# Maxima and sums over the keys by VectorE in 32x32 block transposes, in place of TensorE's transposes

## The chip, the cores and the metric

The kernel runs on the 8 cores of one Trainium2 chip, the same program on each core with its own slice of the batch. The metric is the device time of the slowest core in microseconds (us); the median of several runs is what versions are compared by. The engines of a core are TensorE (PE in the profile; its weight loads are PEld), VectorE (DVE), ScalarE (ACT), GpSimd (POOL) and SyncE (SP), which issues most DMAs. Each works through its own queue in order, and they wait for each other on semaphores.

## What the kernel computes

Each core has one batch element: x is 1024 tokens by 512 features.

```python
xn = layernorm(x)                                  # no gain, no bias
q, k, v = xn @ Wq.T, xn @ Wk.T, xn @ Wv.T          # 512 x 512 weights
weights = softmax(q @ k.T / sqrt(512), axis=-1)    # 1024 x 1024
s = weights @ v
scores = relu(xn @ W1 + b1) @ W2 + b2              # 16 experts
gate = sigmoid(tanh(xn @ Wg1 + bg1) @ Wg2 + bg2)
e = argmax(softmax(scores * gate))
g = silu(xn * expert_scales[e] + expert_biases[e])
out = x + s * g
```

The softmax needs, for each query, the maximum over its 1024 keys, subtracted ahead of the exponential, and the sum of the exponentials over the same keys, by which the result is divided.

## The kernel before

**Layout.** Scores are kept with the keys on the partitions: st_keys has 8 chunks of 128 keys, and each chunk holds 512 queries (one half of the 1024, n = 0 or 1). So a maximum or a sum over the keys is in two parts. Over the 8 chunks it is elementwise on tiles of 128 x 512: VectorE builds most (softmax_max, line 597), GpSimd builds total (sum_chunks, line 346). Over the 128 partitions it needs a transpose. Matmul operands are split into a high and a low part, and each product is three matmuls (SPLIT3).

**Order of TensorE's work.** After the products of the weights (line 766) TensorE works through 40 units of twelve 128x512 matmuls each (line 741): hidden units and y units for both halves of the tokens, then eight score units of the first half of the queries (s, n = 0), eight V units (v), and eight score units of the second half (s, n = 1; U is the number of units, so these are U - 8 to U - 1). Then attend (line 849) multiplies the probabilities with V, tile by tile of 128 queries: 24 matmuls for each of the tiles 0 to 6, tile 7 in two halves of 24 narrower matmuls. Tiles 0 to 3 need the first half's probabilities PT[0], tiles 4 to 7 the second half's.

**Banks.** Units and attends take four PSUM banks in turn (UNIT_BANKS), so a unit waits until the result of the fourth before it has been read: by ScalarE's copy to st_keys for a score unit (st_copied), by VectorE's low part V_lo for a V unit (yv_lo, line 469). An attend waits for the low parts of the probabilities (pt_lo) chunk by chunk in its first tile of each half, and for the finish of the attend four earlier (f_done).

**The maximum of a half.** When all chunks are in, turn_max has TensorE transpose most in four 128x128 blocks into bank 2 (line 817). reduce_max has VectorE reduce the bank to one value per query and widen it to 128 columns (lines 603 and 606). spread_max has TensorE transpose that back into bank 3 (line 824), so that each partition has the maximum of all 512 queries. Then shift (VectorE, line 610) subtracts bank 3 from each score chunk, softmax_exp (ScalarE) takes the exponential and its high part, and split (VectorE, line 469) makes the low part. In the first half this runs beside the V units (softmax_beside, chunk c beside unit first_v + 2 + c); in the second half it runs beside the attends of tiles 0 to 3, in a loop in which splits lag shifts by three chunks.

**The sums of a half.** GpSimd adds the eight chunks of exponentials. turn_sums has TensorE transpose the 128x512 total into a bank (line 831), and denominators has VectorE reduce it, double it and take the reciprocal (lines 621 to 626). finish (lines 633 and 636) scales an attend's result by the reciprocal and by the gate and adds the residual; SP stores it.

**Where the transposes stand in TensorE's queue.** First half: turn_max behind unit first_v, spread_max behind first_v + 1, turn_sums behind first_s[1] + 4. Second half: turn_max(1) in the middle of the first attend, spread_max(1) behind it, turn_sums(1) in the middle of the fifth.

Of the kernel before, what the change touches and what calls it, by code (L numbers as in the profile page):

```python
# [5 lines left out]
F32 = mybir.dt.float32  # L6
F32R = mybir.dt.float32r
U32 = mybir.dt.uint32
ALU = mybir.AluOpType
# [23 lines left out]
def routed_attention_block(nc, x, Wq, Wk, WvT_in, W1g_in, hidden_bias, W2, Wg2, out_bias, expert_table, out):  # L33
# [45 lines left out]
    ROUTER_BANKS = (7, 3)  # L79
    MAX_BANK, SPREAD_BANK = 2, 3  # L80
    DEN_BANKS = (4, 7)
    HALF_D = D // 2
    LEFT, RIGHT = slice(0, HALF_D), slice(HALF_D, D)

    with ExitStack() as ctx:
# [19 lines left out]
        most = sb("most", [P, BANK], F32)  # L105
        most_wide = sb("most_wide", [P, TH, P], F32)
        w2raw = sb("w2raw", [P, HC, LO], F32)
# [13 lines left out]
        minus_half = sb("minus_half", [P, 2], F32)  # L121
        mq = sb("mq", [P, TH], F32)
        rden = sb("rden", [P, NT], F32)
        gt = sb("gt", [P, 3, NT], F32)
        sm = sb("sm", [P, 4, NT], F32)

        sb("skew_high", [P, SKEW], F32)
        with ExitStack() as dies:
# [85 lines left out]
        max_step = sem("max_step")  # L214
        max_turned = sem("max_turned")
        max_done = sem("max_done")
        max_wide = sem("max_wide")
        max_spread = sem("max_spread")
# [4 lines left out]
        summed = sem("summed")  # L223
        den_full = sem("den_full")
        den_step = sem("den_step")
# [58 lines left out]
        def _(pool):  # L284
# [53 lines left out]
            def sum_chunks(n):  # L338

                if n:  # L340
                    pool.wait_ge(den_full, n)
                for c in range(1, NT):
                    pool.wait_ge(p_ready, n * NT + c + 1)
                    if c > 1:
                        pool.wait_ge(summed, n * (NT - 1) + c - 1)
                    pool.tensor_tensor(total[:], st_keys[:, 0, :] if c == 1 else total[:], st_keys[:, c, :],  # L346
                                       ALU.add).then_inc(summed, 1)
# [119 lines left out]
        def _(dve):  # L467
# [132 lines left out]
            def reduce_max(n):  # L600

                dve.wait_ge(max_turned, n + 1)
                dve.tensor_reduce(mq[:], ps[:, MAX_BANK, :].rearrange("p (t k) -> p t k", t=TH), AX.X,
                                  ALU.max).then_inc(max_done, 1)
                dve.wait_ge(max_done, n + 1)
                dve.tensor_copy(most_wide[:], mq[:].unsqueeze(2).to_broadcast([P, TH, P])).then_inc(max_wide, 1)

# [5 lines left out]
            def split(n, c):  # L613
                dve.wait_ge(pt_hi, n * NT + c + 1)
                split_lo(PT[n][1][:, c, :], st_keys[:, c, :], PT[n][0][:, c, :], pt_lo)

            def denominators(n):

                tiles = slice(n * TH, (n + 1) * TH)
                dve.wait_ge(den_full, n + 1)  # L620
                dve.tensor_reduce(den[:, 0, tiles], ps[:, DEN_BANKS[n], :].rearrange("p (t k) -> p t k", t=TH), AX.X,
                                  ALU.add).then_inc(den_step, 1)
# [51 lines left out]
            for u in range(U):  # L674
# [33 lines left out]
                if u == first_v + 1:  # L708
                    shift(0, 0)
                    shift(0, 1)  # L710
                if u == first_s[1] + TH + 1:
                    denominators(0)
# [4 lines left out]
            for c in range(NT + LAG):  # L717
                if c == 0:
                    finish_tile(0)
# [6 lines left out]
            for i in range(2, TH):  # L726
                finish_tile(i)
            denominators(1)
            for i in range(TH, NT):
# [4 lines left out]
        def _(pe):  # L734
# [78 lines left out]

            def turn_max(n):
                pe.wait_ge(max_step, (n + 1) * (NT - 1))
                for t in range(TH):
                    mm = pe.transpose(ps[:, MAX_BANK, t * P:(t + 1) * P], most[:, t * P:(t + 1) * P], ident[:])  # L817
                mm.then_inc(max_turned, 1)

            def spread_max(n):  # L820

                pe.wait_ge(max_wide, n + 1)
                for t in range(TH):
                    mm = pe.transpose(ps[:, SPREAD_BANK, t * P:(t + 1) * P], most_wide[:, t, :], ident[:])  # L824
                mm.then_inc(max_spread, 1)

            def turn_sums(n):

                pe.wait_ge(summed, (n + 1) * (NT - 1))
                for t in range(TH):  # L830
                    mm = pe.transpose(ps[:, DEN_BANKS[n], t * P:(t + 1) * P], total[:, t * P:(t + 1) * P], ident[:])  # L831
                mm.then_inc(den_full, 1)

            def attend(i, piece, cols):
# [6 lines left out]
                for c in range(NT):  # L841
                    if piece in (0, TH):
                        pe.wait_ge(pt_lo, n * NT + c + 1)
                    if piece == 0 and c == TH:
                        turn_max(1)
                    if piece == TH and c == TH:
                        turn_sums(1)
                    for s, (a, m) in enumerate(SPLIT3):
# [4 lines left out]
            for u, (kind, n, c) in enumerate(units):  # L853
# [36 lines left out]
                if u == 5:  # L890
                    turn_x(6)
                    turn_x(7)
                if u == first_v:
                    turn_max(0)
                if u == first_v + 1:
                    spread_max(0)
                if u == first_s[1] + TH:
                    turn_sums(0)
            pe.wait_ge(yv_lo, len(yv_rank))
            for i in range(NT - 1):  # L900
                attend(i, i, slice(0, D))
                if i == 0:
                    spread_max(1)
            for half in range(2):
# [38 lines left out]
```

## Time and profile before

| | |
|---|---|
| runs | 186.04, 186.14, 186.19 us; median 186.14 |
| the profiled execution | 186.32 us, span of its slowest core (core 2) 184.5 us |
| spans of the eight cores | 182.9 to 184.5 us |
| TensorE busy | 177.6 us, 96% of the span |
| VectorE busy | 117.8 us, 64% |
| ScalarE busy | 67.2 us, 36% |
| GpSimd busy | 50.9 us, 28% |

The span runs from the first to the last instruction of a core; the time of an execution is longer by what lies around it. Shares are means over the whole span; the stretch that the change touches begins at about 90 us, with the V units. A line like L741 is that line of the kernel before.

### The profile page before, as it was taken

What the parts mean: (1) busy time and instruction counts of PE and PEld (TensorE: products, weight loads), DVE (VectorE), ACT (ScalarE), POOL (GpSimd) and SP (SyncE); (2) the same over time, 40 slices, a digit from 0 to 9 for tenths busy, and PEclk for the clock granted to TensorE, in tenths of its full rate; (3) what the DMA queues carried; (4) which work ended last, traced back from release to release, by engine and by line L of the source; (5) the groups of instructions that cost most, each with busy time, mean ns of one, the idle gap of its engine ahead of it and who ended that gap; (6) DMA issues with size and microseconds to landing.
All of it is one profiled execution on the core that took longest, in us unless ns stands there. A gap on an engine that the chain in (4) does not pass through costs nothing.

```text
span 184.5 us, 2168 instructions; the slowest of 8 cores (182.9 to 184.5 us)
## 1 busy us (share of the span) xinstructions
PE 177.6 (96%) x824; PEld 147.0 (80%) x824; DVE 117.8 (64%) x221; ACT 67.2 (36%) x114; POOL 50.9 (28%) x43
## 2 busy tenths in 40 slices
PE   6798999999999999999999999999999999999992
PEld 6486788888888888888878888888888888888892
DVE  2569779557212485517886998999424999951151
ACT  4226951631342222222535766635210775000000
POOL 1264923291000000532420554600000399100000
PEclk9999999999999999999999999999999999999998
DMA  7899830000000000197872001960000101021111
GB/s 154 193 293 319 284 134 0 0 0 4 0 0 2 0 0 0 46 239 166 210 191 60 4 0 27 208 220 2 4 0 0 57 0 59 33 84 57 57 57 57
DMA packets 7466, 14.84 MB, mean 80 GB/s; under 512 B 1440, under 2 KB 1952, under 8 KB 7328
## 3 DMA queue, kind: packets, MB, share of 16 engines
q1 hardware_dynamic: 6160, 10.25, 18.7%
q0 software_dynamic: 1152, 4.19, 9.5%
q10 hardware_dynamic: 144, 0.26, 0.5%
q8 instruction: 6, 0.10, 0.2%
q14 instruction: 4, 0.03, 0.1%
HBM read 12.61 MB, written 2.10 MB: 80 GB/s over the span
## 4 chain that ended last, share of the span: by engine, by line
PE 90%; DMA 5%; SPq 2%; DVE 1%; issue 0%
PE ps L741 59%; PE ps L849 24%; DMA xn<-x 5%; PE ps L753 2%; PE ps L766 1%; PE ps L808 1%; SPq L246 1%; SPq L243 1%; PE ps L824 1%; PE ps L831 0%; PE ps L817 0%; SPq L242 0%; DVE st L480 0%; DVE xn L633 0%; DVE xn L491 0%
## 5 line engine op out<-in xcount | busy, mean ns | idle before, releaser
L849 PE MATMUL ps<-V_hi,PT_hi 128*128 128x512 f32 (+1 forms) x72 | 26.6, 370 | 0.0
L849 PE MATMUL ps<-V_hi,PT_lo 128*128 128x512 f32 (+1 forms) x72 | 26.4, 366 | 0.0
L849 PE MATMUL ps<-V_lo,PT_hi 128*128 128x512 f32 (+1 forms) x72 | 26.3, 366 | 0.0
L741 PE MATMUL ps<-yT_hi,xnT_hi 128*128 128x512 f32 x64 | 25.0, 391 | 0.0
L741 PE MATMUL ps<-yT_hi,xnT_lo 128*128 128x512 f32 x64 | 24.9, 389 | 0.0
L741 PE MATMUL ps<-yT_lo,xnT_hi 128*128 128x512 f32 x64 | 24.9, 389 | 0.0
L333 POOL DMA_INDIRECT rows<-expert_table,expert x8 | 8.6, 1074 | 44.0 <-DVE expert L576 33.0
L346 POOL TENSOR_TENSOR total<-total,st_keys 128x512 f32<-128x512 f32 x12 | 18.4, 1534 | 8.0 <-ACT st_keys L416 7.2
L401 ACT ACTIVATE st_keys<-ps 128x512 f32<-128x512 f32 x16 | 9.6, 598 | 27.7 <-PE ps L741 27.7
L469 DVE TENSOR_TENSOR PT_lo<-st_keys,PT_hi 128x512 fp32r<-128x512 f32 x16 | 18.7, 1183 | 0.0
L597 DVE TENSOR_TENSOR most<-most,st_keys 128x512 f32<-128x512 f32 x12 | 8.3, 692 | 12.2 <-ACT st_keys L401 11.8
L633 DVE SCALAR_TENSOR_TENSOR xn<-ps,rden,xn 128x512 f32<-128x512 f32 (+1 forms) x9 | 6.2, 687 | 14.6 <-PE ps L849 14.6
L849 PEld LDWEIGHTS ps<-V_hi,PT_lo 128*128 128x128 f32 x72 | 13.6, 189 | 2.2
L849 PEld LDWEIGHTS ps<-V_lo,PT_hi 128*128 128x128 f32 x72 | 13.6, 189 | 2.1
L849 PEld LDWEIGHTS ps<-V_hi,PT_hi 128*128 128x128 f32 x72 | 13.6, 189 | 2.1
L416 ACT ACTIVATE st_keys<-st_keys 128x512 f32<-128x512 f32 x16 | 10.0, 626 | 12.3 <-DVE st_keys L610 12.3
L741 PEld LDWEIGHTS ps<-yT_hi,xnT_lo 128*128 128x128 f32 x64 | 12.0, 188 | 2.5
L741 PEld LDWEIGHTS ps<-yT_lo,xnT_hi 128*128 128x128 f32 x64 | 12.0, 188 | 2.5
L741 PEld LDWEIGHTS ps<-yT_hi,xnT_hi 128*128 128x128 f32 x64 | 12.0, 188 | 2.5
L741 PE MATMUL ps<-xnT_hi,A_hi 128*128 128x512 f32 x32 | 12.7, 396 | 0.0
L741 PE MATMUL ps<-WvT_hi,xnT_hi 128*128 128x512 f32 x32 | 12.6, 395 | 0.0
L741 PE MATMUL ps<-xnT_hi,w1g_hi 128*128 128x512 f32 x32 | 12.5, 392 | 0.0
(108 smaller groups left out, 342.7 us busy)
## 6 DMA issues: line engine op xcount, KB each, us to landing
xres<-x SPq DMA_DIRECT2D x1, 2048.0 KB, 11.3
out<-xres SPq DMA_DIRECT2D x7, 256.0 KB, 2.2
xn<-x SPq DMA_DIRECT2D x4, 256.0 KB, 8.2
w1g_raw<-W1g SPq DMA_DIRECT2D x4, 256.0 KB, 8.5
xn<-x SPq DMA_DIRECT2D x1, 1024.0 KB, 10.7
wv_raw<-WvT SPq DMA_DIRECT2D x1, 1024.0 KB, 11.1
wq_raw<-Wq SPq DMA_DIRECT2D x3, 256.0 KB, 7.5
wk_raw<-Wk SPq DMA_DIRECT2D x3, 256.0 KB, 7.7
```

The lines of the kernel that those rows point to most:

```text
L243: sp.dma_start(wk_raw[:, k, :], Wk[feat, :]).then_inc(wk_loaded[k], 16)
L246: sp.dma_start(xn[:, tiles, :], x_tiles[:, tiles, :]).then_inc(x_loaded[i], 16)
L333: pool.indirect_dma_start(out=rows[:, t % GS, :], out_offset=None, in_=expert_table, in_offset=bass.IndirectOffsetOnAxis(ap=expert[:, t:t ...
L346: pool.tensor_tensor(total[:], st_keys[:, 0, :] if c == 1 else total[:], st_keys[:, c, :], ALU.add).then_inc(summed, 1)
L401: act.activation(st_keys[:, c, :], src, ACT.Copy).then_inc(st_copied, 1)
L416: act.activation(st_keys[:, c, :], st_keys[:, c, :], ACT.Exp, scale=SCALE).then_inc(p_ready, 1)
L469: dve.tensor_tensor(dst, src, hi.bitcast(F32), ALU.subtract).then_inc(done, 1)
L597: dve.tensor_tensor(most[:], st_keys[:, 0, :] if c == 1 else most[:], st_keys[:, c, :], ALU.max).then_inc(max_step, 1)
L633: dve.scalar_tensor_tensor(out=xn[:, i, cols], in0=src, scalar=rden[:, i:i + 1], in1=xn[:, i, cols], op0=ALU.mult, op1=ALU.mult).then_inc( ...
L741: mm = pe.matmul(dst, stat(a, k), mov(m, k), start=(k == 0 and s == 0), stop=(k == KC - 1 and s == 2))
L753: mm = pe.transpose(ps[:, XT_BANKS[t], k * P:(k + 1) * P], xn[:, t, k * P:(k + 1) * P], ident[:])
L849: mm = pe.matmul(dst, PT[n][a][:, c, first:first + P], V[m][:, c, cols], start=(c == 0 and s == 0), stop=(c == NT - 1 and s == 2))
```

## The change

TensorE transposes nothing for the softmax any more. Both reductions over the partitions are done on VectorE with its transpose, which transposes 32x32 blocks in place of the whole.

For a maximum, VectorE transposes most in blocks into most_turned (in the place of most_wide) and reduces each block row: each of the four groups of 32 partitions then has, for every block of 32 queries, one maximum per query over its own 32 keys (128 x 16). Four small copies bring the groups side by side onto the first 32 partitions, a small reduction takes the maximum of the four, three small copies bring it back to the other groups, and a block transpose of the values, each repeated 32 times, writes the spread maximum into bank 3.

The sums go the same way up to the block sums (turn_sums, now on VectorE); place_sums then puts them with 16 copies of 32 x 4 where denominators' reduction finds the four parts of a query in one partition. In the first half, turning comes behind unit U - 4, eight copies behind U - 3, eight behind U - 2, and the denominators behind U - 2 too (before: behind first_s[1] + 5, which is U - 3). In the second half all of it comes behind finish_tile(3). The first finish of the second half's loop moves from ahead of the first shift to ahead of the third. GpSimd's second sums wait for the first half's denominators in place of the transposes of its sums. One spacing tile grows by 8 columns as mq goes.

```diff
--- before.py
+++ after.py
@@ -77,8 +77,7 @@
     UNIT_BANKS = (6, 5, 0, 1)
     XT_BANKS = (4, 5, 6, 7, 4, 2, 4, 2)
     ROUTER_BANKS = (7, 3)
-    MAX_BANK, SPREAD_BANK = 2, 3
-    DEN_BANKS = (4, 7)
+    SPREAD_BANK = 3
     HALF_D = D // 2
     LEFT, RIGHT = slice(0, HALF_D), slice(HALF_D, D)
 
@@ -103,7 +102,7 @@
         with ExitStack() as dies:
             w2s = sb("w2s", [P, HC // 2 + 1, P], F32R, dies)
         most = sb("most", [P, BANK], F32)
-        most_wide = sb("most_wide", [P, TH, P], F32)
+        most_turned = sb("most_turned", [P, BANK], F32)
         w2raw = sb("w2raw", [P, HC, LO], F32)
         total = sb("total", [P, BANK], F32)
         den = sb("den", [P, 2, NT], F32)
@@ -119,12 +118,11 @@
         mv = sb("mv", [P, NT, 2], F32)
         rstd = sb("rstd", [P, 2, NT], F32)
         minus_half = sb("minus_half", [P, 2], F32)
-        mq = sb("mq", [P, TH], F32)
         rden = sb("rden", [P, NT], F32)
         gt = sb("gt", [P, 3, NT], F32)
         sm = sb("sm", [P, 4, NT], F32)
 
-        sb("skew_high", [P, SKEW], F32)
+        sb("skew_high", [P, SKEW + 8], F32)
         with ExitStack() as dies:
             A = [sb(f"A_{p}", [P, KC, D], F32R, dies) for p in ("hi", "lo")]
             w1g = [sb(f"w1g_{p}", [P, HC, KC, P], F32R, dies) for p in ("hi", "lo")]
@@ -213,15 +211,19 @@
         st_copied = sem("st_copied")
         max_step = sem("max_step")
         max_turned = sem("max_turned")
+        block_max = sem("block_max")
+        max_gathered = sem("max_gathered")
         max_done = sem("max_done")
-        max_wide = sem("max_wide")
+        max_copied = sem("max_copied")
         max_spread = sem("max_spread")
         shifted = sem("shifted")
         p_ready = sem("p_ready")
         pt_hi = sem("pt_hi")
         pt_lo = sem("pt_lo")
         summed = sem("summed")
-        den_full = sem("den_full")
+        sums_turned = sem("sums_turned")
+        block_sum = sem("block_sum")
+        sums_placed = sem("sums_placed")
         den_step = sem("den_step")
         o_full = sem("o_full")
         f_done = sem("f_done")
@@ -338,7 +340,7 @@
             def sum_chunks(n):
 
                 if n:
-                    pool.wait_ge(den_full, n)
+                    pool.wait_ge(den_step, 3 * n)
                 for c in range(1, NT):
                     pool.wait_ge(p_ready, n * NT + c + 1)
                     if c > 1:
@@ -599,11 +601,25 @@
 
             def reduce_max(n):
 
+                quads = P // LO
+                top = slice((1 + quads) * E, (2 + quads) * E)
+                dve.wait_ge(max_step, (n + 1) * (NT - 1))
+                dve.transpose(most_turned[:], most[:]).then_inc(max_turned, 1)
                 dve.wait_ge(max_turned, n + 1)
-                dve.tensor_reduce(mq[:], ps[:, MAX_BANK, :].rearrange("p (t k) -> p t k", t=TH), AX.X,
+                dve.tensor_reduce(most[:, 0:E], most_turned[:].rearrange("p (b k) -> p b k", k=LO), AX.X,
+                                  ALU.max).then_inc(block_max, 1)
+                dve.wait_ge(block_max, n + 1)
+                for g in range(quads):
+                    dve.tensor_copy(most[0:LO, (1 + g) * E:(2 + g) * E], most[g * LO:(g + 1) * LO, 0:E]).then_inc(max_gathered, 1)
+                dve.wait_ge(max_gathered, (n + 1) * quads)
+                dve.tensor_reduce(most[0:LO, top], most[0:LO, E:(1 + quads) * E].rearrange("p (g b) -> p b g", g=quads), AX.X,
                                   ALU.max).then_inc(max_done, 1)
                 dve.wait_ge(max_done, n + 1)
-                dve.tensor_copy(most_wide[:], mq[:].unsqueeze(2).to_broadcast([P, TH, P])).then_inc(max_wide, 1)
+                for g in range(1, quads):
+                    dve.tensor_copy(most[g * LO:(g + 1) * LO, top], most[0:LO, top]).then_inc(max_copied, 1)
+                dve.wait_ge(max_copied, (n + 1) * (quads - 1))
+                dve.transpose(ps[:, SPREAD_BANK, :].rearrange("p (b k) -> p b k", k=LO),
+                              most[:, top].unsqueeze(2).to_broadcast([P, BANK // LO, LO])).then_inc(max_spread, 1)
 
             def shift(n, c):
                 dve.wait_ge(max_spread, n + 1)
@@ -614,11 +630,27 @@
                 dve.wait_ge(pt_hi, n * NT + c + 1)
                 split_lo(PT[n][1][:, c, :], st_keys[:, c, :], PT[n][0][:, c, :], pt_lo)
 
+            def turn_sums(n):
+
+                dve.wait_ge(summed, (n + 1) * (NT - 1))
+                dve.transpose(most_turned[:], total[:]).then_inc(sums_turned, 1)
+                dve.wait_ge(sums_turned, n + 1)
+                dve.tensor_reduce(total[:, 0:E], most_turned[:].rearrange("p (b k) -> p b k", k=LO), AX.X,
+                                  ALU.add).then_inc(block_sum, 1)
+
+            def place_sums(n, q):
+
+                quads = P // LO
+                dve.wait_ge(block_sum, n + 1)
+                for g in range(quads):
+                    dve.tensor_copy(total[q * LO:(q + 1) * LO, E + g * TH:E + (g + 1) * TH],
+                                    total[g * LO:(g + 1) * LO, q:E:quads]).then_inc(sums_placed, 1)
+
             def denominators(n):
 
                 tiles = slice(n * TH, (n + 1) * TH)
-                dve.wait_ge(den_full, n + 1)
-                dve.tensor_reduce(den[:, 0, tiles], ps[:, DEN_BANKS[n], :].rearrange("p (t k) -> p t k", t=TH), AX.X,
+                dve.wait_ge(sums_placed, (n + 1) * (P // LO) ** 2)
+                dve.tensor_reduce(den[:, 0, tiles], total[:, E:2 * E].rearrange("p (g t) -> p t g", t=TH), AX.X,
                                   ALU.add).then_inc(den_step, 1)
                 dve.wait_ge(den_step, 3 * n + 1)
                 dve.tensor_scalar(den[:, 1, tiles], den[:, 0, tiles], 2.0, None, ALU.mult).then_inc(den_step, 1)
@@ -708,14 +740,19 @@
                 if u == first_v + 1:
                     shift(0, 0)
                     shift(0, 1)
-                if u == first_s[1] + TH + 1:
+                if u == U - 4:
+                    turn_sums(0)
+                if u in (U - 3, U - 2):
+                    place_sums(0, 2 * (u - U + 3))
+                    place_sums(0, 2 * (u - U + 3) + 1)
+                if u == U - 2:
                     denominators(0)
 
 
             reduce_max(1)
             LAG = 3
             for c in range(NT + LAG):
-                if c == 0:
+                if c == 2:
                     finish_tile(0)
                 if c == NT - 2:
                     finish_tile(1)
@@ -725,6 +762,9 @@
                     split(1, c - LAG)
             for i in range(2, TH):
                 finish_tile(i)
+            turn_sums(1)
+            for q in range(P // LO):
+                place_sums(1, q)
             denominators(1)
             for i in range(TH, NT):
                 finish_tile(i)
@@ -811,26 +851,6 @@
                 if c == HC - 1:
                     mm.then_inc(r_full, 1)
 
-            def turn_max(n):
-                pe.wait_ge(max_step, (n + 1) * (NT - 1))
-                for t in range(TH):
-                    mm = pe.transpose(ps[:, MAX_BANK, t * P:(t + 1) * P], most[:, t * P:(t + 1) * P], ident[:])
-                mm.then_inc(max_turned, 1)
-
-            def spread_max(n):
-
-                pe.wait_ge(max_wide, n + 1)
-                for t in range(TH):
-                    mm = pe.transpose(ps[:, SPREAD_BANK, t * P:(t + 1) * P], most_wide[:, t, :], ident[:])
-                mm.then_inc(max_spread, 1)
-
-            def turn_sums(n):
-
-                pe.wait_ge(summed, (n + 1) * (NT - 1))
-                for t in range(TH):
-                    mm = pe.transpose(ps[:, DEN_BANKS[n], t * P:(t + 1) * P], total[:, t * P:(t + 1) * P], ident[:])
-                mm.then_inc(den_full, 1)
-
             def attend(i, piece, cols):
                 n, first = i // TH, (i % TH) * P
                 dst = ps[:, UNIT_BANKS[piece % 4], 0:cols.stop - cols.start]
@@ -841,10 +861,6 @@
                 for c in range(NT):
                     if piece in (0, TH):
                         pe.wait_ge(pt_lo, n * NT + c + 1)
-                    if piece == 0 and c == TH:
-                        turn_max(1)
-                    if piece == TH and c == TH:
-                        turn_sums(1)
                     for s, (a, m) in enumerate(SPLIT3):
                         mm = pe.matmul(dst, PT[n][a][:, c, first:first + P], V[m][:, c, cols], start=(c == 0 and s == 0),
                                        stop=(c == NT - 1 and s == 2))
@@ -890,17 +906,9 @@
                 if u == 5:
                     turn_x(6)
                     turn_x(7)
-                if u == first_v:
-                    turn_max(0)
-                if u == first_v + 1:
-                    spread_max(0)
-                if u == first_s[1] + TH:
-                    turn_sums(0)
             pe.wait_ge(yv_lo, len(yv_rank))
             for i in range(NT - 1):
                 attend(i, i, slice(0, D))
-                if i == 0:
-                    spread_max(1)
             for half in range(2):
                 attend(NT - 1, NT - 1 + half, slice(half * HALF_D, (half + 1) * HALF_D))
 
```

## Rows read from the trace of the kernel before

**Rows 1.** Spans and mean granted TensorE clock of the cores, the slowest core:

```profile
core 2: 184.5 us, clock 0.996
```

**Rows 2.** TensorE's waits: who waited for whom, total us, times, longest:

```profile
PE ps L774 <- POOL ident L287: 1.5, 1, 1.5
...
PE ps L766 <- DVE Wq_lo L469: 0.3, 1, 0.3
```

**Rows 3.** The chain that ended last, in order of time: start, us, what:

```profile
14.96 0.23 DVE mv L483 x2
...
63.52 29.93 PE ps L741 x132
93.45 0.44 PE ps L817 x4
93.88 2.75 PE ps L741 x12
96.64 0.54 PE ps L824 x4
97.17 29.96 PE ps L741 x132
127.14 0.44 PE ps L831 x4
127.58 8.21 PE ps L741 x36
...
138.51 0.44 PE ps L817 x4
...
141.70 0.44 PE ps L824 x4
...
161.23 0.44 PE ps L831 x4
```

**Rows 4.** VectorE's groups by line and shape: busy us, mean ns, idle before:

```profile
L538 DVE STREAM_TRANSPOSE Z<-ps 32x128 f32<-32x128 f32 x16 | 4.9, 307 | 0.4
...
L624 DVE TENSOR_SCALAR den<-den 128x4 f32<-128x4 f32 x2 | 0.3, 170 | 0.1
...
L669 DVE CAST w2s<-w2raw 128x64 fp32r<-128x64 f32 x1 | 0.3, 267 | 0.0
```

**Rows 5.** VectorE in order of time, eight block transposes in a row:

```profile
64.34 2.68 DVE L538 STREAM_TRANSPOSE Z<-ps 32x128 f32<-32x128 f32 x8
```

**Rows 6.** VectorE in order of time, 95 to 159 us: start, us, what:

```profile
95.32 0.68 DVE L603 TENSOR_REDUCE mq<-ps 128x4 f32<-128x512 f32 x1
...
97.30 0.69 DVE L469 TENSOR_TENSOR V_lo<-ps,V_hi 128x512 fp32r<-128x512 f32 x1 [0.84 <-ACT V_hi L361]
...
103.97 0.68 DVE L469 TENSOR_TENSOR V_lo<-ps,V_hi 128x512 fp32r<-128x512 f32 x1
...
117.30 0.68 DVE L581 TENSOR_TENSOR xn<-xn,rows 128x512 f32<-128x512 f32 x1
...
131.01 0.69 DVE L597 TENSOR_TENSOR most<-most,st_keys 128x512 f32<-128x512 f32 x1 [1.91 <-ACT st_keys L401]
...
133.79 0.69 DVE L597 TENSOR_TENSOR most<-most,st_keys 128x512 f32<-128x512 f32 x1 [0.46 <-ACT st_keys L401]
136.45 0.69 DVE L597 TENSOR_TENSOR most<-most,st_keys 128x512 f32<-128x512 f32 x1 [1.97 <-ACT st_keys L401]
...
141.85 0.75 DVE L633 SCALAR_TENSOR_TENSOR xn<-ps,rden,xn 128x512 f32<-128x512 f32 x1 [1.71 <-PE ps L849]
...
143.24 2.47 DVE L610 TENSOR_TENSOR st_keys<-st_keys,ps 128x512 f32<-128x512 f32 x4
...
153.67 5.18 DVE L469 TENSOR_TENSOR PT_lo<-st_keys,PT_hi 128x512 fp32r<-128x512 f32 x4
```

**Rows 7.** TensorE in order of time, two first matmuls of a group:

```profile
110.65 0.39 PE L741 MATMUL ps<-WvT_hi,xnT_hi 128*128 128x512 f32 x1
...
158.35 0.39 PE L849 MATMUL ps<-V_hi,PT_hi 128*128 128x512 f32 x1
```


## The prediction

> **What bounds the kernel now.** I read the spans of the cores first. The slowest core ran 184.5 us at a granted clock of 0.996 [rows 1], so no core is held back by its clock. The profiled execution took 186.32 us, so 1.82 us lie outside the span; the sum below is made against 186.32. The median of the runs shown is 186.14, 0.18 lower, and the same saving is taken off it.
>
> Then TensorE's own waits: four, 3.3 us in all, the longest 1.5 and the shortest 0.3 [rows 2]. They belong to lines 774, 753 and 766, the warm-up, the turning of x and the products of A. No unit (line 741) and no attend (line 849) ever waits. Then the chain that ended last, in order of time [rows 3]: from 63.52 on it is TensorE, piece after piece with no other engine in between. 132 matmuls take 29.93 us, 0.2267 each, and the six groups of four transposes that this change removes stand in the chain as pieces of their own. So every microsecond that leaves TensorE's queue there leaves the time, as long as VectorE, to which the work goes, doesn't make TensorE wait. The forecast is therefore two questions: what the transposes cost TensorE, and how late VectorE may come.
>
> **What is removed from TensorE.** 0.44 + 0.54 for maxima of the first half, 0.44 for its sums, and 0.44 + 0.44 + 0.44 for the second half: 2.74 us. The matmuls behind a group also run a little wide: the 12 between the first two groups take 2.75 where 12 x 0.2267 is 2.72 (0.03), the next 132 take 29.96 instead of 29.93 (0.03), the 36 behind the first sums 8.21 instead of 8.16 (0.05) [rows 3]. For the three groups of the second half I take 0.11 together, by the same rows. That is 0.22, and **2.96 us** in all. Up to the second half's attend (its fourth 128 queries on), all but the last 0.47 of it is gone: 2.49 us.
>
> **What is added on VectorE, one maximum.** The trace has no block transpose over 128 partitions. The nearest is of 32x128 from PSUM, 0.307 us [rows 4]; instructions of a few elements take 0.17 [rows 4], so 128 columns cost 0.137, 512 cost 0.55, and a whole transpose 0.72 if all four partition groups go at once. The maximum over 512 takes 0.68 on VectorE now, and takes 0.72 with the 0.03 or so of a dependent start [rows 6]. The small copies (32x16, 32x4): from below, two small instructions that overlap take 0.23 together [rows 3], a step of 0.06; from above, a cast of 64 elements takes 0.27 [rows 4], 0.30 with its start. I take 0.20 (0.17 and a dependent start), because 4 or 16 elements are nearest to the 0.17 row, and because instructions that move from one group of 32 partitions to the next don't overlap here: eight block transposes took 2.68, 0.335 each, more than the 0.307 of one alone [rows 4, 5]. The Trainium skill states this as a rule (VectorE: DVE Perf Modes, Two Vector instructions with no wait between them): an instruction whose operand starts in another quadrant than the last one's is held until the earlier ones have finished. The trace agrees, with 0.335 against 0.307; without the rule the 30 copies below would be 4.2 us shorter, and the time the same.
>
> So one maximum is 0.72 (transpose) + 0.72 (reduce) + 4 x 0.20 (gather) + 0.30 (reduce of 64, by the cast) + 3 x 0.20 (copies back) + 0.72 (transpose into PSUM) = **3.86 us**. Of before, 1.15 goes (the reduction and the widening copy). The sums of a half: 0.72 + 0.72 + 16 x 0.20 = **4.64 us**, with the reduction and two small instructions of the denominators unchanged.
>
> **Is VectorE in time, place by place.** *V units.* VectorE comes to the maximum at 95.32 and ends it at 99.18; the V_lo that started at 97.30 starts then, 1.88 late [rows 6], and the shifts, exponentials and splits behind it on VectorE and ScalarE as much. TensorE is by then 1.04 earlier. The tightest reuse of a score bank is the V_lo that ended at 104.65 [rows 6] and freed the bank of the unit starting at 110.65 [rows 7]: 6.0 us. 6.0 - 1.88 - 1.04 leaves 3.1, so TensorE doesn't wait. GpSimd's sums come as late; who needs them now is VectorE itself, where the turning of the sums waits for the last of them, with the rest of VectorE's queue behind it. In the first half that is four units after the last exponential, and in the second half behind the last split and two finishes, so neither wait should hold.
>
> *Second half's scores.* From 117.30 to the end of the last maximum step at 137.14 VectorE spans 19.84 us, of which it idled 1.91 + 0.46 + 1.97 = 4.34 for score copies [rows 6]; work 15.50. The change adds 4.64 there (the sums in three units; denominators only move) and the start is late by 1.88: 119.18 + 15.50 + 4.64 = 139.32. The last score copy, TensorE being 1.5 earlier, would allow about 135.6, so VectorE is now the late one, by some 3.7. ScalarE's score copies don't queue behind this: they wait for splits and sums of the first half, which are past. What waits is the second maximum: done at 139.32 + 3.86 = 143.18.
>
> *Second half's probabilities.* Before, VectorE went from the first finish at 141.85, over the shift at 143.24, to the last split at 158.85 [rows 6]: 17.0 us of the same shifts, splits and two finishes, now from 143.18 to 160.18. Moving the first finish behind two shifts only hands ScalarE its first exponential earlier. TensorE comes to the second half's first attend at 158.35 - 2.49 = 155.86 [rows 7], and to its last chunk 21 matmuls later, at 160.62. Margin: **0.44 us**. That is cautious: nothing that VectorE waits for in the V units is given back in it, though those waits shrink when it is late. With copies of 0.06 the margin is 4.6.
>
> *Tail.* From 160.18 VectorE does two finishes (1.39 each, 141.85 to 143.24 [rows 6]), the sums (4.64) and the denominators (1.12, as 0.72 + 2 x 0.20), to 168.7, then the finish of the fifth tile, to 170.1. Its bank is wanted by the last half-tile, three attends of 24 matmuls and a half one after 155.86, near 175. The later finishes wait for TensorE again, so the ends of kernel and queue are as before. GpSimd's second sums now wait for the denominators of the first half, some microseconds before the first exponential they need. SP's load of the residual waits for the last V unit, and comes 1 us earlier.
>
> Sum: 186.32 - 2.96 + 0 = 183.36 on the profiled execution; **183.2** against the median.
>
> **Rivals.**
> *A: VectorE's queue reaches TensorE.* If the copies cost 0.30, 30 of them (7 + 16 + 7) before the last split make it 3.0 later, 2.6 beyond the margin; TensorE waits in the second half's first attend, and 185.7 follows. For it: VectorE has hardly an idle stretch left from 95 to 160 by the sums above. Against it: the 0.17 row, and the uncounted idle. Here lies "no change" too, at a wait of 2.6 to 3.3. The Trainium skill's advice for a 128x128 transpose (VectorE: DVE Perf Modes, Rules for kernel authors) is TensorE where PSUM will do, against this change; in rows it is 0.44 of TensorE against 3.86 or 4.64 of VectorE, and it holds here if VectorE's end passes 160.62. Chance 0.11.
>
> *B: slower, by block transposes that go one group of partitions after another.* The place is each of the five before the last split (two per maximum, one of sums). Four times 0.55 and 0.17 make 2.37 instead of 0.72, 1.65 more, 8.25 in all. Less the margin of 0.44 TensorE waits 7.8; less the gain of 2.96 the time is 4.85 longer, 191.0. It decides from (2.96 + 0.44) / 5 = 0.68 more, a transpose of 1.40 us. For it: the only transposes in the trace work on one group of 32 at a time, and so cannot tell. Against it: every other VectorE instruction of 512 columns here takes 0.68 to 0.69 on 128 partitions [rows 6]. The Trainium skill gives 311 ns for a 128x128 bf16 transpose on VectorE (VectorE: DVE Perf Modes, The three transpose paths); by it, as an estimate, the groups go side by side. Chance 0.08.
>
> **How the numbers follow.** The forecast (no wait of TensorE added) has 0.81. Its own range is the saving of 2.74 to 3.1, and the runs' spread of 0.15: 182.9 to 183.5. The range given reaches into A, halfway to the copies' bound: 182.8 to 184.8; what is left out is the rest of A, and B, and a little below. A measurement tells 0.2%, 0.37 us. Faster 0.89 (the forecast and most of A), same 0.03 (the end of A), slower 0.08 (B).
>
> **What would show it.** Lines 817, 824 and 831 gone; TensorE without a wait behind 20 us; the chain from 63 us on units and attends alone, the span shorter by 2.96. The block transposes near 0.69 each; copies 0.17 and not overlapping; one maximum near 3.9 from its transpose to its end. VectorE without idle up to the last split, its end between 156 and 160.2. It is wrong if TensorE waits for a split in the second half's first attend, for a V_lo in the V units, or if the matmuls run wider than 0.2267 apart.

## The result and the profile after

The median fell from 186.13 us to 183.5 (183.2 to 183.76 in four runs), a ratio of 0.9845 with a 95% interval of 0.9811 to 0.9879. The profiled execution took 183.34 us, 2.98 less than the 186.32 of the one before; its slowest core is core 3, with a span of 181.5. The 2.96 us of the prediction are a ratio of 0.984, inside the interval. Times below are of executions in which no core ran at a lower clock throughout, and where a profiled execution had such cores, a core at full clock is read.

Spans and clock of the cores after, the slowest core (answers to [rows 1]):

```profile
core 3: 181.5 us, clock 0.991
```

TensorE's waits after (who waited for whom, total, times, longest; answers to [rows 2]):

```profile
PE ps L814 <- POOL ident L289: 1.5, 1, 1.5
PE ps L806 <- ACT Wk_hi L363: 1.2, 1, 1.2
PE ps L806 <- DVE Wq_lo L471: 0.8, 1, 0.8
```

All three belong to the warm-up and the products of A; none to a unit (now line 781) or an attend (line 865). The chain after, in order of time (start, us, what; answers to [rows 3]):

```profile
63.87 70.72 PE ps L781 x312
134.59 43.84 PE ps L865 x216
178.44 0.03 issue
178.46 0.49 DVE xn L665
...
178.98 0.42 DVE xres L668
```

And the end of the chain before, which [rows 3] doesn't reach:

```profile
161.67 19.39 PE ps L849 x108
...
181.60 0.43 DVE xres L636
```

Where [rows 3] had units broken up by lines 817, 824 and 831, there are now two pieces: 312 matmuls at 0.2267 us each, the last 26 units (two y units, then scores, V units and scores), and all the attends. From 63.87 to 178.43 they take 114.56 us. The same work before ran from 63.52 to TensorE's last matmul at 181.06, 117.54 us. The difference, **2.98 us**, is the gain; the term said 2.96.

The new instructions on VectorE, by line and shape (busy us, mean ns, idle before; answers to [rows 4]):

```profile
L646 DVE COPY total<-total 32x4 f32<-32x4 f32 x32 | 5.1, 161 | 1.0
...
L621 DVE STREAM_TRANSPOSE ps<-most 128x512 f32<-128x512 f32 x2 | 1.5, 726 | 0.1
L607 DVE STREAM_TRANSPOSE most_turned<-most 128x512 f32<-128x512 f32 x2 | 1.4, 708 | 0.0
...
L613 DVE COPY most<-most 32x16 f32<-32x16 f32 x8 | 1.3, 164 | 0.3
...
L653 DVE TENSOR_REDUCE den<-total 128x4 f32<-128x16 f32 x2 | 0.4, 180 | 0.1
```

VectorE after, in order of time, at the first maximum, the sums of the first half and the second half's softmax (answers to [rows 5, 6]):

```profile
95.67 0.70 DVE L607 STREAM_TRANSPOSE most_turned<-most 128x512 f32<-128x512 f32 x1
...
97.13 0.75 DVE L613 COPY most<-most 32x16 f32<-32x16 f32 x4
...
99.56 0.69 DVE L471 TENSOR_TENSOR V_lo<-ps,V_hi 128x512 fp32r<-128x512 f32 x1
...
106.23 0.68 DVE L471 TENSOR_TENSOR V_lo<-ps,V_hi 128x512 fp32r<-128x512 f32 x1
...
116.61 0.68 DVE L583 TENSOR_TENSOR xn<-xn,rows 128x512 f32<-128x512 f32 x1
...
131.03 1.49 DVE L646 COPY total<-total 32x4 f32<-32x4 f32 x8
...
135.46 0.69 DVE L599 TENSOR_TENSOR most<-most,st_keys 128x512 f32<-128x512 f32 x1
...
140.08 1.28 DVE L626 TENSOR_TENSOR st_keys<-st_keys,ps 128x512 f32<-128x512 f32 x2
...
151.95 4.09 DVE L471 TENSOR_TENSOR PT_lo<-st_keys,PT_hi 128x512 fp32r<-128x512 f32 x4
```

And the matmuls on TensorE that could have waited: the unit that reuses the bank of that V_lo at 106.23, and chunks 5 and 7 (the last) of the second half's first attend (answers to [rows 7]):

```profile
109.95 0.39 PE L781 MATMUL ps<-WvT_hi,xnT_hi 128*128 128x512 f32 x1
...
159.59 0.39 PE L865 MATMUL ps<-V_hi,PT_hi 128*128 128x512 f32 x1
...
160.95 0.39 PE L865 MATMUL ps<-V_hi,PT_hi 128*128 128x512 f32 x1
```

The bank was free at 106.91 (106.23 + 0.68), 3.0 us ahead of its unit. The last split ended at 156.04, 4.9 us ahead of its matmuls. The tightest chunk is number 5 (of 0 to 7). Its split is one of the last four:

```profile
153.06 1.77 DVE L471 TENSOR_TENSOR PT_lo<-st_keys,PT_hi 128x512 fp32r<-128x512 f32 x1
```

It ended at 154.83, 4.8 us ahead of its matmuls at 159.59.

### The profile page after: what moved, and what is told of

Read it like the earlier page. It is cut to its first block, busy times and chain, and to the rows that moved or that the text cites. A ratio compares the mean times of both kernels' runs of the same rounds, so it can differ in the third digit from the quotient of the medians.

```text
span 181.5 us, 2172 instructions; the slowest of 8 cores (180.3 to 181.5 us)
## 1 busy us (share of the span) xinstructions
PE 174.9 (96%) x800; PEld 145.6 (80%) x800; DVE 126.1 (69%) x275; ACT 66.9 (37%) x114; POOL 51.7 (28%) x43
## 4 chain that ended last, share of the span: by engine, by line
PE 94%; DMA 2%; DVE 1%; ACT 1%; issue 0%
PE ps L781 60%; PE ps L865 24%; PE ps L806 7%; DMA wq_raw<-Wq 2%; PE ps L793 2%; PE ps L848 2%; DVE Wq_lo L471 1%; ACT Wq_hi L363 0%; DVE xn L665 0%; DVE xres L668 0%; ACT Wk_hi L363 0%
## 5 line engine op out<-in xcount | busy, mean ns | idle before, releaser
L348 POOL TENSOR_TENSOR total<-total,st_keys 128x512 f32<-128x512 f32 x12 | 19.3, 1606 | 4.2 <-ACT st_keys L418 3.7
L471 DVE TENSOR_TENSOR PT_lo<-st_keys,PT_hi 128x512 fp32r<-128x512 f32 x16 | 15.5, 981 | 0.0
L781 PE MATMUL ps<-xnT_hi,A_lo 128*128 128x512 f32 x32 | 12.5, 390 | 0.0
```

What stands on the lines that cost most here:

```text
L471: dve.tensor_tensor(dst, src, hi.bitcast(F32), ALU.subtract).then_inc(done, 1)
L781: mm = pe.matmul(dst, stat(a, k), mov(m, k), start=(k == 0 and s == 0), stop=(k == KC - 1 and s == 2))
```

## Experiments

### TensorE's queue alone

Is the gain only the time of TensorE's queue? The transposes go back into it with no reader and no wait, at the six places; VectorE's work stays.

```diff
+            def idle_turn():
+                for t in range(TH):
+                    pe.transpose(ps[:, 2, t * P:(t + 1) * P], ident[:], ident[:])
...
+                    if piece in (0, TH) and c == TH:
+                        idle_turn()
...
+                if u in (first_v, first_v + 1, first_s[1] + TH):
+                    idle_turn()
...
+                if i == 0:
+                    idle_turn()
```

> The changed kernel with 24 transposes of the identity put back into TensorE's queue at the places where the removed ones stood; nobody reads or awaits them, and VectorE's work stays as changed. If the gain is the time of TensorE's queue alone (my theory), the whole 2.96 us come back: 186.1 to 186.6, no difference from the kernel before, and TensorE still waits for nothing behind 20 us. If part of the gain came from elsewhere (the maximum ready earlier, banks 2, 4 and 7 free, fewer waits between engines), the time stays below 185.5 by that part.

Measured: ratio to before 1.0019 (0.9997 to 1.004), 186.53 against 186.63 in the same set. The last part of its chain (start, us, what; line 856 is idle_turn):

```profile
64.11 29.92 PE ps L781 x132
94.03 0.44 PE ps L856 x4
94.47 2.75 PE ps L781 x12
...
162.14 19.42 PE ps L871 x108
```

From 64.11 to 181.56 it is 117.45 us, 2.89 more than after. The 0.09 that is missing to 2.98 is about what the first spread of the maximum took above an idle group: 0.54 in [rows 3], 0.44 here. So the gain goes when TensorE's queue gets 24 idle transposes back, and no part of it that shows came from earlier maxima or from fewer waits between engines.

### One part alone

The maxima on VectorE, the sums as before: turn_sums, its semaphore and its two places in TensorE's queue come back, and turn_sums and place_sums leave VectorE's.

```diff
-            turn_sums(1)
-            for q in range(P // LO):
-                place_sums(1, q)
...
+                    if piece == TH and c == TH:
+                        turn_sums(1)
...
+                if u == first_s[1] + TH:
+                    turn_sums(0)
```

> Only the maxima are on VectorE; the sums are transposed by TensorE again, at their old places. TensorE's queue gets two of the six groups back, 0.44 each and 0.03 to 0.05 of wider matmuls behind each: 0.96 us, so 184.3 to 184.7, two thirds of the gain. If the gain hung on the maxima alone, which stand ahead of the shifts, it would stay at 183.5; if it hung on the sums, 185.5 or more.

Measured: 184.42, ratio 0.9888 (0.9873 to 0.9904). Its chain runs from 63.78 to 179.32, 115.54 us, 0.98 more than after; 0.96 was expected. So the gain divides by groups of transposes, two of six for 0.98 of 2.98, as a sum over one queue does.

### How late VectorE may come

Extra block transposes, each waiting for the last, in the second maximum (4 or 10 of them) or in the first (6):

```diff
...
+                if n:                        # late_first_6: if n == 0
+                    for i in range(4):       # late_10: 10, late_first_6: 6
+                        dve.transpose(most_turned[:], most[:]).then_inc(max_again, 1)
+                        dve.wait_ge(max_again, i + 1)
```

> The changed kernel with four more block transposes of 128x512 on VectorE in the second maximum, each waiting for the last: 4 x 0.74 = 2.96 us later from there to the last split. By the margin of the prediction's cautious sum (0.44) TensorE waits 2.5 us in the second half's first attend: 186.0. By the trace of the changed kernel (last split ends at 156.04, its chunk's matmuls start near 160.95) the margin is 4.9: no wait, 183.5.

> Ten more block transposes in the second maximum, 7.4 us. By the cautious margin of 0.44 TensorE waits 7.0: 190.5. By the traced margin of 4.9 it waits 2.5: 186.0, in the second half's first attend, on the last splits. If VectorE could never hold TensorE up, 183.5.

> Six more block transposes in the first maximum, 6 x 0.74 = 4.4 us, ahead of the V units' banks. The prediction gave the tightest bank 3.1 us of margin and the trace of the changed kernel shows 3.1 to 3.4 there: TensorE waits 1.0 to 1.3 us in the V units for low parts of V, and the time is 1.0 to 1.3 longer than the changed kernel's. If VectorE regains the delay ahead of the banks by shorter splits, or ScalarE copies past it, there is no wait and the time is the changed kernel's. If the delay added up with the later work, the first attend of the second half would wait as well, 3 us or more.

*late_4*: the four took 2.95 us. TensorE waits for nothing behind its start, and units and attends take 70.72 and 43.84 us, 114.56 as after. The cautious margin of 0.44 is refuted. The ratio is 0.989 (0.9872 to 0.9908), an interval that overlaps that of after. Its 184.42 us are 0.9 above the 183.5 of after, in another set of runs. In its profiled execution the difference lies ahead of the change: the slowest core came to its last 26 units at 64.57, where the slowest core of after came at 63.87. What made it late there was not tried.

*late_10*: 186.59 us, ratio 1.0006 (0.9976 to 1.0036): the gain is all gone. Its waits, the longest row:

```profile
PE ps L870 <- DVE PT_lo L472: 2.0, 3, 0.7
```

It is the second half's first attend that waits, for the splits. From 63.89 to its last matmul at 181.38 it is 117.49, 2.93 more than after, where the margin of the last chunk gave 2.5. The matmuls that waited, and the one behind the first of them:

```profile
158.98 0.50 PE L870 MATMUL ps<-V_hi,PT_hi 128*128 128x512 f32 x1 [0.57 <-DVE PT_lo L472]
159.32 0.40 PE L870 MATMUL ps<-V_lo,PT_hi 128*128 128x512 f32 x1
...
160.68 0.51 PE L870 MATMUL ps<-V_hi,PT_hi 128*128 128x512 f32 x1 [0.73 <-DVE PT_lo L472]
...
162.37 0.50 PE L870 MATMUL ps<-V_hi,PT_hi 128*128 128x512 f32 x1 [0.71 <-DVE PT_lo L472]
```

The waits fall on chunks 3, 4 and 5, and not on the last as expected. Chunk 5 decides: the ten transposes delay VectorE by 7.5 us, 2.7 beyond that chunk's margin of 4.8, and its first matmul comes at 162.37 instead of 159.59. The splits of chunks 3 to 5 are long ones, which GpSimd's adds hold up (see the section on the shorter splits); the last two come 0.6 apart and catch up. The idle time on record, 2.0 us, is less than the loss. By the profile, matmuls otherwise overlap, 0.39 us each at 0.2267 apart; one that waits has lost that overlap, 0.16, and the next starts 0.34 behind it, 0.11 more than 0.2267. In three restarts that is 0.8 of the missing 0.9.

*late_first_6*: a ratio of 0.9949 (0.9889 to 1.001) where the changed kernel, run in the same set, had 0.9873 (0.9801 to 0.9944). The intervals overlap, so the trace has to tell. TensorE's wait there:

```profile
PE ps L786 <- DVE V_lo L472: 0.7, 1, 0.7
```

From 65.27 on, units and attends take 116.16 us, 1.6 more than after, where 1.0 to 1.3 was expected. The six transposes, and the units whose first matmul took 0.50:

```profile
97.80 4.44 DVE L612 STREAM_TRANSPOSE most_turned<-most 128x512 f32<-128x512 f32 x6
```

```profile
106.16 0.50 PE L786 MATMUL ps<-WvT_hi,xnT_hi 128*128 128x512 f32 x1
...
109.90 0.50 PE L786 MATMUL ps<-WvT_hi,xnT_hi 128*128 128x512 f32 x1 [0.72 <-DVE V_lo L472]
...
112.81 0.50 PE L786 MATMUL ps<-WvT_hi,xnT_hi 128*128 128x512 f32 x1
```

Three units restart, though only one is on record as a wait. The last of them is the unit of the prediction: at 109.95 in after, and here, where the core is 1.40 later, due at 111.35. It comes at 112.81, 1.46 late, which is the delay of 4.5 less a margin of 3.0. So the bank of the V units is a real limit, at the place and nearly at the size that the prediction gave (3.1).

No attend waits, but VectorE's delay did reach the second half:

```profile
157.16 4.09 DVE L472 TENSOR_TENSOR PT_lo<-st_keys,PT_hi 128x512 fp32r<-128x512 f32 x4
```

```profile
163.94 0.39 PE L870 MATMUL ps<-V_hi,PT_hi 128*128 128x512 f32 x1
```

The last split ends at 161.25, 2.7 us ahead of its matmuls where after had 4.9. The margin there took the rest of the delay.

The changed kernel itself in that set:

> The changed kernel as it is, beside the next two on one chip. 183.2 to 184.0, 2.6 to 3.0 below the kernel before on the same chip; in the trace 114.56 us from the first V unit but one to TensorE's last matmul on every undisturbed core.

Measured 183.7 us against 186.42, and 114.56 us from the start of the last 26 units to the last matmul on all eight cores.

### The order of finish and sums

```diff
-                if c == 2:
+                if c == 0:
                     finish_tile(0)
```

> The changed kernel with the first finish back ahead of the first shift of the second half. By the trace VectorE comes there at 140.1 and the attend's result is complete near 140.2, so it waits next to nothing; the first exponential starts 1.4 us later, the last split at most 1.4 later, of a margin of 4.9. Time unchanged, 183.5. If the order mattered for the time, 184 or more.

> The first finish ahead of the first shift of the second half again, for a time. By the trace of an undisturbed core of its first run TensorE waits for nothing and takes the same 114.56 us, so the time is that of the changed kernel within 0.4, though VectorE's last four splits take 5.18 us there and 4.09 in the changed kernel. If the order mattered, 184.5 or more.

The first gave 183.78 us in a single execution, and in the trace 70.72 and 43.84 us for units and attends, TensorE without a wait in them. The second: 183.58 us, ratio 0.9845 (0.9815 to 0.9876), that of the change itself, and the same 114.56 us. The order makes no difference to the time.

```diff
                 if u == U - 4:
                     turn_sums(0)
-                if u in (U - 3, U - 2):
-                    place_sums(0, 2 * (u - U + 3))
-                    place_sums(0, 2 * (u - U + 3) + 1)
-                if u == U - 2:
+                    for q in range(P // LO):
+                        place_sums(0, q)
                     denominators(0)
```

> The first half's sums are not spread: turning, 16 copies and denominators all behind score unit U - 4. The work is the same 5.7 us in one piece; the maximum steps of the units behind it come up to 4 us late and VectorE catches up by the second maximum, since the total is unchanged. ScalarE reads the banks, not VectorE, so TensorE waits for nothing: 183.5. If the spreading is needed, TensorE waits for a bank or the second maximum is later, and the time is 184 or more.

183.54 us in the median of three executions, with a ratio of 0.982 whose interval is wide (0.9613 to 1.0027), so the trace has to tell: 70.72 and 43.84 us, no wait of TensorE in them. The spreading over three units is not needed for the time.

### Why the splits became shorter

The changed kernel's splits (PT_lo) took less than those of before, which nobody had predicted. The rows of the group, before:

```profile
L469 DVE TENSOR_TENSOR PT_lo<-st_keys,PT_hi 128x512 fp32r<-128x512 f32 x16 | 18.7, 1183 | 0.0
```

and after:

```profile
L471 DVE TENSOR_TENSOR PT_lo<-st_keys,PT_hi 128x512 fp32r<-128x512 f32 x16 | 15.5, 981 | 0.0
```

Two experiments: GpSimd's adds cut to 8 columns (this leaves the sums of the other columns out; a memset fills them), and the kernel before with a delay.

```diff
-                    pool.tensor_tensor(total[:], st_keys[:, 0, :] if c == 1 else total[:], st_keys[:, c, :],
+                    pool.tensor_tensor(total[:, 0:8], st_keys[:, 0, 0:8] if c == 1 else total[:, 0:8], st_keys[:, c, 0:8],
...
+            pool.memset(total[:], 1.0).then_inc(total_set, 1)
```

> The changed kernel with GpSimd's adds cut to 8 of 512 columns, so the denominators are not the sums (a memset fills the rest); VectorE's work is unchanged. If the splits that take 1.2 to 1.8 us are held up by GpSimd's adds, all 16 take 0.68 to 0.75, and VectorE's last split ends some 4 us earlier. The time stays at 183.5, as the splits set nothing. If the long splits have another cause, their mean stays near 0.98.

On core 1 the group reads:

```profile
L474 DVE TENSOR_TENSOR PT_lo<-st_keys,PT_hi 128x512 fp32r<-128x512 f32 x16 | 10.7, 686 | 0.0
```

All splits are short, and the last one ends 17.96 us after the first attend's start on that core, against 21.45 after: 3.5 earlier. Units and attends take 70.72 and 43.84 as ever. So GpSimd's adds hold the splits up, by 15.5 - 10.7 = 4.8 us in the changed kernel and, against the same 10.7, by 8.0 before.

Which of the two is held shows in the order of their starts. The first two splits of after:

```profile
103.90 1.81 DVE L471 TENSOR_TENSOR PT_lo<-st_keys,PT_hi 128x512 fp32r<-128x512 f32 x1
...
106.83 0.68 DVE L471 TENSOR_TENSOR PT_lo<-st_keys,PT_hi 128x512 fp32r<-128x512 f32 x1
```

and the first two adds:

```profile
103.86 1.29 POOL L348 TENSOR_TENSOR total<-st_keys 128x512 f32<-128x512 f32 x1 [8.69 <-ACT st_keys L418]
107.05 1.61 POOL L348 TENSOR_TENSOR total<-total,st_keys 128x512 f32<-128x512 f32 x1 [1.89 <-ACT st_keys L418]
```

Where the add starts first, it takes 1.29 us and the split 1.8; where the split starts first, the split takes 0.68 and the add 1.6 or more. The first six pairs before and after all fall this way: in three of the six before the add comes first, and in one of the six after. The Trainium skill has the rule (SBUF — State Buffer, Who interferes with whom): a VectorE instruction with two SBUF inputs contends with a GpSimd instruction that reads SBUF, over a shared port that one of them holds. The trace agrees: the shifts and the V_lo, which read one input from PSUM, take 0.67 to 0.69 throughout, and what is long reads two inputs from SBUF: the splits, and beside the add at 116.78 also an operation on xn and rows (1.66 at 117.32).

The second experiment, the delay:

```diff
...
+                if n == 0:
+                    dve.wait_ge(max_wide, 1)
+                    for i in range(3):
+                        if i:
+                            dve.wait_ge(max_again, i)
+                        dve.tensor_reduce(mq[:], ps[:, MAX_BANK, :].rearrange("p (t k) -> p t k", t=TH), AX.X,
+                                          ALU.max).then_inc(max_again, 1)
```

> The kernel before, with three idle reductions on VectorE (2.16 us) behind the first maximum's widening copy, so that the first half's splits come as late as in the changed kernel, with TensorE doing every transpose. If lateness alone turns the order in which splits and GpSimd's adds meet, the low part of the probabilities falls from a mean of 1.18 us to about 1.0, and the time stays at 186.1. If the shorter splits have another cause in the change, the mean stays at 1.18.

Measured: no change of the time (ratio 1.0033, 0.994 to 1.0125), and a mean between the two:

```profile
L470 DVE TENSOR_TENSOR PT_lo<-st_keys,PT_hi 128x512 fp32r<-128x512 f32 x16 | 17.6, 1115 | 0.0
```

In the V units, splits of 1.8 us are three before, two here and one after; idle_transposes, with VectorE's work of after and TensorE's queue of before, has two as well. Lateness alone removes one of them, then; the second goes only where TensorE's V units come earlier as well, and why it does was not tried. The rest is in the second half: with the finish ahead (finish_ahead_2) the mean is 1.05 and its last four splits take 5.18 us, as in [rows 6], against 4.09 after. Here the moved finish is what changes how the two engines meet.

## Why the prediction was right

**What bounds the kernel**: right. TensorE without a gap behind its start, before and after; idle transposes in its queue take back 2.89 of 2.98.

**TensorE's term**: 2.96 predicted, 2.98 in the trace, and 0.98 for the sums' share where 0.96 was expected. The matmuls that run wide behind each group (0.22 in all) were needed for this: the groups themselves sum to 2.74.

**The price of a maximum**: 3.86 predicted, 95.67 to 99.56 measured, 3.89. The block transposes take 0.70 to 0.73 (0.72 predicted), so rival B, groups of partitions one after another, is excluded. The copies take 0.161 to 0.164, and eight of them 1.49, 0.186 each, where 0.20 was taken: they don't overlap, as the row of eight block transposes had it.

**The V units**: V_lo predicted at 99.18, found at 99.56, of which 0.35 is that this core came to its last 26 units later (63.87 for 63.52). A margin of 3.1 predicted, 3.0 in the trace; late_first_6 shows that it is real. VectorE was said to have no idle stretch up to the last split; it kept one, 1.25 us ahead of a V_lo at 103.29.

**The second half's margin**: the term that was mis-sized, 0.44 for 4.9. The text called its sum cautious; the parts of the 4.5 can be read. VectorE came to 117.30's row of [rows 6] at 116.61 where 119.53 (119.18 + 0.35) was predicted: 2.9 regained in the V units, 2.2 by two splits that now start ahead of their add (1.8 to 0.7 each) and the rest by less idle. The denominators' reduction was called unchanged, but it reads 16 columns in place of 512 and takes 0.18 where a reduction of 512 columns takes 0.68 [rows 6], 0.5 less. The copies were cheaper by 0.2. And the stretch from the first shift to the last split took 15.96 for 17.0, by the moved finish: with the finish back in front (finish_ahead_2) it took 17.0 again. Nothing of this reached the time, as the wait that it guards against is not there with either margin; it made rival A look nearer than it was. late_4 would have cost 2.5 us by the predicted margin and cost TensorE nothing.

**The sum**: 183.36 for the profiled execution, measured 183.34. That they agree to 0.02 is partly luck: the slowest core of after came to its last 26 units 0.35 later than that of before, and from the end of VectorE's last operation to the end of the span it took 2.1 us (179.40 to 181.5) where before took 2.5 (182.03 to 184.5). The two cancel, and no instruction of the change stands in either. What the forecast explains is 117.54 against 114.56. Against the medians 2.96 was forecast and 2.63 measured, both inside the interval. What differs from core to core lies mostly ahead of the last 26 units: from there every core of after takes the same 114.56 us to its last matmul, while the cores came there between 62.57 and 63.87.

## What to carry to other kernels

Where the chain of work is one engine without a gap, an edit is worth what it takes out of that engine's queue, the small widening of the instructions behind it included; what it adds elsewhere costs nothing until a wait appears, and then a little more than one for one (2.93 us in late_10 for 2.7 beyond the margin, 1.6 in late_first_6 for 1.5). Such a margin is best taken from the place where the waiting instruction stands, chunk by chunk, and tried with a deliberate delay: the kernel could have lost 4.8 us more on VectorE in the second half, but only 3 in the first. A sum made of the old durations can miss the margin widely, since a later engine meets its neighbours at other moments.

## What had not been expected of the hardware

The splits' dependence on whether GpSimd's add starts just ahead of them or just behind (1.8 or 0.68 us for one instruction, above). And the start: on core 3 of the profiled execution after, TensorE's granted clock fell soon after it had begun. The first two stretches of that core (us, TensorE busy and count, weight loads, VectorE, ScalarE, GpSimd, clock, DMA share, GB/s):

```profile
0.00:8.00 8.00, 4.52 (x17) 3.64 (x18) 3.17 (x21) 3.51 (x6) 2.16 (x9) 0.99 0.75 195
8.00:12.00 4.00, 4.00 (x12) 3.17 (x11) 2.23 (x6) 1.26 (x2) 2.56 (x2) 0.60 1.03 284
```

A mean of 0.60 from 8 to 12 us, so most of that stretch at 1.2 of 2.4 GHz, after TensorE had been busy for 4.52 of the first 8 us. Core 2 of the same execution, busy for 6.38 of them, kept 1.00 and came to its last 26 units 1.2 us earlier. But core 0 kept 1.00 as well, and was busy for less:

```profile
0.00:8.00 8.00, 4.43 (x17) 3.61 (x18) 3.08 (x21) 2.96 (x6) 2.02 (x8) 1.00 0.73 182
8.00:12.00 4.00, 4.00 (x19) 3.32 (x18) 1.60 (x3) 1.79 (x3) 2.59 (x2) 1.00 0.94 277
```

So busy time alone doesn't tell which core's clock falls. Nor is the clock all that makes a core late: core 4 kept 1.00 in both stretches and came to its last 26 units at 63.64, only 0.23 ahead of core 3. This was seen, and not tried; the cause stays open.
